# The replicated loads of dt and du: issued by ScalarE behind the last exp of a d, not by the sync engine

## What was changed

The two loads for a d leave the sync engine's program and are issued by ScalarE: for the first two d of a chunk ahead of its loop, for d+2 right behind the sixth exp of d. The waits are the same, on all exps of the d two before (`exp`) and on its `wb` (`w`). The buffers, sizes and access patterns stay as they are.

```diff
-    def q_rep(q, dd):
+    def a_rep(a, dd):
         c, d = dd // DH, dd % DH
         if dd >= 2:
-            q.wait_ge(s["exp"], 6 * (dd - 1))
-            q.wait_ge(s["w"], 2 * (dd - 1))
-        q.dma_start(out=sl(dtr, (dd % 2) * TN, TN),
+            a.wait_ge(s["exp"], 6 * (dd - 1))
+            a.wait_ge(s["w"], 2 * (dd - 1))
+        a.dma_start(out=sl(dtr, (dd % 2) * TN, TN),
                     in_=AP(g_dt.tensor, (c * DH + d) * H * TN,
                            [[0, 8], [TN, 16], [1, TN]])
                     ).then_inc(s["rdt%d" % (dd % 2)], 16)
-        q.dma_start(out=sl(dur, (dd % 2) * TN, TN),
+        a.dma_start(out=sl(dur, (dd % 2) * TN, TN),
                     in_=AP(g_du.tensor, (c * DH + d) * H * TN,
                            [[0, 8], [TN, 16], [1, TN]])
                     ).then_inc(s["rdu%d" % (dd % 2)], 16)
...
 def sync_program(q):
...
         for c in range(NC):
-            dt_stored(q, 2 * c + 2)
-            q_rep(q, c * DH)
...
             for j in range(NJ):
-                if j % NT == 0 and j // NT + 1 < DH:
-                    q_rep(q, c * DH + j // NT + 1)
...
 def scalar_program(a):
...
+            dt_stored(a, 2 * c + 2)
+            a_rep(a, c * DH)
+            a_rep(a, c * DH + 1)
             for j in range(NJ):
                 a_exp(a, c, j)
+                if j % NT == 5 and j // NT + 2 < DH:
+                    a_rep(a, c * DH + j // NT + 2)
```

More of the change, by code:

```diff
@@ L395, in q_out_store @@
                         ).then_inc(s["xt_ld%d" % (o % 2)], 16)
-    def q_rep(q, dd):
-        c, d = dd // DH, dd % DH
-        if dd >= 2:
-            q.wait_ge(s["exp"], 6 * (dd - 1))
-            q.wait_ge(s["w"], 2 * (dd - 1))
-        q.dma_start(out=sl(dtr, (dd % 2) * TN, TN),
-                    in_=AP(g_dt.tensor, (c * DH + d) * H * TN,
-                           [[0, 8], [TN, 16], [1, TN]])
-                    ).then_inc(s["rdt%d" % (dd % 2)], 16)
-        q.dma_start(out=sl(dur, (dd % 2) * TN, TN),
-                    in_=AP(g_du.tensor, (c * DH + d) * H * TN,
-                           [[0, 8], [TN, 16], [1, TN]])
-                    ).then_inc(s["rdu%d" % (dd % 2)], 16)
     def q_ystore(q, c, blk):
@@ L907, in a_exp @@
                      func=AF.Exp, scale=col(C_A + ti)).then_inc(s["exp"], 1)
+    def a_rep(a, dd):
+        c, d = dd // DH, dd % DH
+        if dd >= 2:
+            a.wait_ge(s["exp"], 6 * (dd - 1))
+            a.wait_ge(s["w"], 2 * (dd - 1))
+        a.dma_start(out=sl(dtr, (dd % 2) * TN, TN),
+                    in_=AP(g_dt.tensor, (c * DH + d) * H * TN,
+                           [[0, 8], [TN, 16], [1, TN]])
+                    ).then_inc(s["rdt%d" % (dd % 2)], 16)
+        a.dma_start(out=sl(dur, (dd % 2) * TN, TN),
+                    in_=AP(g_du.tensor, (c * DH + d) * H * TN,
+                           [[0, 8], [TN, 16], [1, TN]])
+                    ).then_inc(s["rdu%d" % (dd % 2)], 16)
     def a_carry(a, c, j):
```

## The program it belongs to

```python
dt = softplus(einsum('blhr,dr->blhd', dt_x, dt_proj_w) + dt_proj_b)
A = -exp(A_log)
def step(h, inp):
    dt_t, b_t, c_t, u_t = inp
    a_bar = exp(dt_t[..., None] * A[None, :, None, :])
    h = a_bar * h + (dt_t * u_t)[..., None] * b_t[:, :, None, :]
    y_t = einsum('bhds,bhs->bhd', h, c_t)
    return (h, y_t)
...
y = y @ out_proj_w.T + out_proj_b
x1 = residual + y
h2 = rmsnorm(x1, norm2_w)
mlp = silu(h2 @ gate_w.T) * (h2 @ up_w.T) @ down_w.T
...
return x + (x1 + mlp) * silu(ffn_quantized(xn))
```

## The kernel as it stood

| what | value |
|---|---|
| time, median of 3 runs | 5961.43 us (5952.74 to 5978.49) |
| profiled execution: its own time, span of its slowest core | 5959.92 us, 5958.4 us |
| DVE busy | 5125.7 us (86%) |
| POOL busy | 3429.9 us (58%) |
| PE busy | 3038.1 us (51%) |
| ACT busy | 2767.8 us (46%) |
| queue of the sync engine's transfers (q1) | 551.96 MB, 38.0% of 16 engines' span |
| scan hb (L1143), two groups of 768 | 1755.7 + 1706.8 us |
| wb (L1126), 512 of them | 964.7 us |

### One profiled run, no edit

How to read it: one execution, slowest core, us unless ns; L and a number is a source line. 1 busy time by engine, 2 the same in 40 slices (tenths; PEclk the granted TensorE clock), 3 DMA queues, 4 the chain that set the end, 5 groups by cost and what they waited for, 6 DMA issues and landing times.

```text
span 5958.4 us, 50339 instructions; the slowest of 8 cores (5922.2 to 5958.4 us)
## 1 busy us (share of the span) xinstructions
PE 3038.1 (51%) x9743; PEld 1088.3 (18%) x9936; DVE 5125.7 (86%) x3161; ACT 2767.8 (46%) x4009; POOL 3429.9 (58%) x1660
## 2 busy tenths in 40 slices
PE   2443353533356556354546556444446656533388
PEld 1211111200012122121112212111112212100033
DVE  1269988899899999999989999999979999999733
ACT  4546565544433333656544444656643343334321
POOL 2036665677666656657556666666645666677600
PEclk9665665755577777566777866576677666555588
DMA  7544556421244344343344444344344344212244
GB/s 109 101 124 88 94 119 84 120 60 47 51 104 99 111 101 110 77 105 83 83 118 96 124 97 113 79 95 92 80 115 97 101 113 104 74 47 51 64 159 149
DMA packets 300015, 571.96 MB, mean 96 GB/s; under 512 B 59520, under 2 KB 116992, under 8 KB 299072
## 3 DMA queue, kind: packets, MB, share of 16 engines
q1 hardware_dynamic: 298432, 551.96, 38.0%
q0 software_dynamic: 1280, 16.78, 2.8%
HBM read 502.57 MB, written 99.63 MB: 101 GB/s over the span
## 4 chain that ended last, share of the span: by engine, by line
DVE 42%; issue 19%; PE 13%; ACT 11%; DMA 9%; POOL 3%; SPq 1%; DVEq 1%; ACTq 0%; POOLq 0%
DVE hb L1143 32%; DVE wb L1126 7%; ACT pa L906 4%; PE pg L615 4%; PE pg L602 4%; POOL mb L1249 3%; DMA dur<-g_du 2%; DMA wst<-g_op 2%; DMA g_xn<-fa 2%; PE pg L556 1%; PE pg L626 1%; DMA g_du<-ba 1%; PE pg L543 1%; DMA wst<-g_pw 1%; DMA wst<-g_bcw 1%
## 5 line engine op out<-in xcount | busy, mean ns | idle before, releaser
L1249 POOL TENSOR_TENSOR mb<-hb,bcl 128x1024 bf16<-128x1024 f32 x1536 | 3287.2, 2143 | 2166.4 <-DVE wb L1126 1709.7
L906 ACT ACTIVATE pa<-dtr,cols 128x1024 f32<-128x1024 f32 x1536 | 1714.6, 1117 | 2483.7 <-DVE hb L1143 2456.1
L639 PE MATMUL py<-mb,sel 128*128 128x512 bf16 x3005 | 1209.8, 517 | 1716.2 <-POOL mb L1249 1432.6
L1143 DVE TENSOR_TENSOR_SCAN hb<-pa,cy,wb 128x1024 f32<-128x1024 f32 x768 | 1755.7, 2329 | 0.7 <-DVE wb L1126 0.4
L1143 DVE TENSOR_TENSOR_SCAN hb<-pa,wb 128x1024 f32<-128x1024 f32 x768 | 1706.8, 2268 | 7.2 <-ACT cy L912 4.4
L1126 DVE TENSOR_TENSOR wb<-dur,bcl 128x3072 bf16<-128x3072 bf16 x512 | 964.7, 1884 | 91.6 <-DMA dur<-g_du 91.5
L639 PEld LDWEIGHTS py<-mb,sel 128*128 128x128 bf16 x3072 | 287.4, 110 | 2537.4 <-issue 2469.9
L602 PE MATMUL pg<-ba,wst 128*128 128x512 bf16 x2007 | 617.6, 473 | 210.3 <-DVE fa L1078 196.1
L615 PE MATMUL pg<-ba,wst 128*128 128x512 bf16 x1005 | 322.8, 490 | 159.8 <-DVE fa L1092 152.3
L556 PE MATMUL pg<-ba,wst 128*128 128x512 bf16 x1251 | 334.8, 418 | 128.3 <-ACT fa L852 68.6
L602 PEld LDWEIGHTS pg<-ba,wst 128*128 128x128 bf16 x2048 | 232.5, 116 | 593.4 <-issue 538.0
(11 more groups left out here) (95 smaller groups left out, 2280.3 us busy)
## 6 DMA issues: line engine op xcount, KB each, us to landing
dtr<-g_dt SPq DMA_DIRECT2D x256, 512.0 KB
dur<-g_du SPq DMA_DIRECT2D x256, 256.0 KB
wst<-g_gu SPq DMA_DIRECT2D x128, 512.0 KB, 9.2
wst<-g_dn SPq DMA_DIRECT2D x64, 512.0 KB, 3.7
wst<-g_bcw SPq DMA_DIRECT2D x96, 256.0 KB, 4.3
fa<-x SPq DMA_DIRECT2D x32, 512.0 KB, 8.2
g_xn<-fa SPq DMA_DIRECT2D x32, 512.0 KB, 14.7
wst<-g_pw SPq DMA_DIRECT2D x64, 256.0 KB, 8.8
```

Source lines behind the costliest of these rows:

```text
L639: i = t.matmul(out=sl(py, hf * 512, 512), lhsT=sl(sel, d8 * 128, 128), rhs=sl(mb, (J % 4) * TN + hf * 512, 512), start=first, stop=last, s ...
L906: a.activation(out=sl(pa, (J % 2) * TN, TN), in_=sl(dtr, (dd % 2) * TN, TN), func=AF.Exp, scale=col(C_A + ti)).then_inc(s["exp"], 1)
L1143: v.tensor_tensor_scan(out=sl(hb, (J % 3) * TN, TN), data0=sl(pa, (J % 2) * TN, TN), data1=sl(wb, (g % 2) * 3072 + (j % 3) * TN, TN), init ...
L1249: g.tensor_tensor(out=sl(mb, (J % 4) * TN, TN), in0=sl(hb, (J % 3) * TN, TN), in1=sl(bcl, ((c % 2) * 12 + 6 + ti) * TN, TN), op=ALU.mult). ...
```

## On the chip

Change in run time: +0.41%.

The changed kernel took 5976.42 us (median of 20 runs, 5952.92 to 6005.26) against 5946.66 us for the kernel before in the same measurement (20 runs). The ratio is 1.0041, with a 95% interval of 1.0023 to 1.0059: slower by about 24 us by the ratio (the medians differ by 29.8 us). The profiled execution's slowest core spans 5984.8 us.

What follows compares the result with a forecast made beforehand. The prediction took VectorE to bound the kernel inside the loop, busy 86% of the span. Its terms summed as 5961 - 35 - 10 + 25 = 5941 us, with a range of 5890 to 6005 us eight times in ten.

Steps and rivals of the forecast that it cites:

- the exp is hardly late: In the loop on ScalarE: a pair of issues takes 1.18 us, an exp is done 1.2 us early, so little delay.
- the room between two exps: On ScalarE in the loop: an exp takes 1.12 us, a scan 2.33 us, so an exp is done 1.2 us early.
- 302 us: ScalarE time added by two issues for each d, 256 x 2 x 0.59 us; some 25 us was to reach VectorE.
- way to the slower side: ScalarE's long issues hold up scans: 16 us, plus 100 us for a third of the added issue time; sum 6032 us.
- within half a per cent: Whole kernel: the case of a time within 0.5% of the kernel before, chance 0.41; 5941 us at its faster edge.
- The gain in the waits for `du`: VectorE's waits, nearly all in chunk 0: of 91.5 us, 35 to 40 us removable; 35 us taken off.
- The gain from a freer sync engine: The sync engine loses its wait for the exps, so weight loads go out somewhat earlier: 10 us taken off.

## Afterwards

### Why the prediction was wrong

**Main cause.** The forecast was a small gain, to 5941 us from 5961; measured was a loss, ratio 1.0041 (1.0023 to 1.0059). While GpSimd's casts of weights (transfers that convert f32 to bf16) run in the first of the four chunks (chunk 0), an issue of the load of `du` is held for 10 to 19 us one to four times on a core, whichever engine makes it. On the sync engine a hold makes later loads late; on ScalarE it also stops the exps, the carries (the last column of a scan, copied by ScalarE for a later scan) and the norms' steps that VectorE needs next. VectorE's waits for carries in that chunk rose from 2.7 to 34.3 us and those for norms from 6.7 to 27.2 us, means over the cores, 52 us together; against that stand 18 us less of waiting for `du` and 11 us less for its stores. With ScalarE issuing only in the first chunk the kernel kept the loss (1.0038, 1.0019 to 1.0058); with ScalarE issuing only in the other three it was faster than before (0.9979, 0.9962 to 0.9995). With the casts moved ahead of the loop the long holds were gone, and the first chunk was no longer than with the sync engine (1225.5 against 1231.3 us). So the casts' share of that chunk was 37 us with the sync engine issuing (1268.6 to 1231.3 us) and 60 us with ScalarE (1285.5 to 1225.5 us).

**The step that failed: the exp is hardly late.** The prediction priced an issue on ScalarE by its ordinary length, 0.59 us, found that a pair fits into the room between two exps, and let a tenth to a twelfth of 302 us, 25 us, reach VectorE. The ordinary length was right (0.58 us in the median), but it hid the tail. The ordinary issues nearly fit: in chunks 1 to 3 VectorE waited 0.8 us for exps and nothing for carries, and 13 us more for norms (11.6 to 24.7 us). The larger damage, the 52 us in chunk 0, came mostly from a handful of issues. Their length stood in the row that gave the price, as its largest value of 16.4 us. The prediction named that value as its way to the slower side, but only once, and as an addition to a third of the 302 us. Kept to chunk 0, the change cost 0.38%, some 23 us of 5942. The measured time lies inside the stated range (5890 to 6005 us) and within half a per cent, to which 0.41 was given; the direction was wrong.

**The gain in the waits for `du`.** Some 35 us were to be saved in chunk 0, on the ground that the sync engine was held there by other transfers ahead of a load. 18 us were saved in it (52.7 to 34.7 us), and 11.8 us in the whole kernel (98.7 to 86.9 us, means over the cores). The ground was only partly right: with the casts out of the way the same loads, still by the sync engine, left 20.6 us of waiting, so it was the casts more than the engine's order. A load waits beside a cast whichever engine issues it: in one hold on ScalarE no packet of the load of `dt` began for some 18 us after its issue. In the starts of chunks 2 and 3, where the forecast had no change, the waits rose by about 4 us each (12.8 to 16.8, 12.6 to 16.3).

**The gain from a freer sync engine.** 10 us were counted, and the direction was right. VectorE's waits for TensorE's projections, whose weights the sync engine now loads earlier, fell from 36.7 to 11.9 us between 1660 and 5600 us, those for the stores of `du` in chunk 0 from 11.9 to 0.9. Most of it came back: 10 us as waits for loads of `xn`, besides the 13 us for norms and 6 us more for `du` (46.0 to 52.2). All of VectorE's waits in chunks 1 to 3 fell by 7.7 us (233.2 to 225.5), and these chunks became 12.3 us shorter (4007.2 to 3994.9). The kernel that keeps ScalarE out of chunk 0 is faster by about as much, 0.21%; how that gain divides is not shown.

**Two queues, the same engines.** The Trainium skill, DMA: Bandwidth & Descriptors, section "Issuing engines are not separate DMA queues", says that transfers from any engine end on the same 16 DMA engines and interleave there, and that starting them from several engines saves only the sequencer's time, which is usually small beside the transfer. That the engines are the same agrees: the loads on another queue were held as before, up to 17.49 us by the sync engine and 18.91 us by ScalarE, over the eight cores. The interleaving did not show during one hold on ScalarE: for 21 us the cast's packets had 98.5% of the 16 engines' time, and no packet of ScalarE's queue began. The "usually small" is no guide there either: one issue took 18.45 us against 0.58 us in the median.

**What stays open.** Why some casts keep the DMA engines for 20 us and more and others land in 6 us is not shown, nor by what the second issue has to wait until the load ahead of it moves. In the profiled executions 6 us more were spent ahead of the loop and 8 us more behind it, though little or nothing of either part's work was changed. Behind the loop the cores of either kernel differ by over 20 us among themselves (304 to 343 us with the change, 305 to 329 us before). Chunk 0 of the kernel with ScalarE only in chunks 1 to 3 took 1257.9 us, against 1268.6 us before with the same order of work in it; so differences of some 10 us between stages of single profiled executions are not to be leaned on, and what is said of the whole change rests on the timed ratios.

### What to carry to other kernels

Price a transfer's issue by its longest value too, and by when that falls, not by its median alone: the engine that issues is held for as long as the issue is. An engine in whose order something is due within a few microseconds is a poor place for a transfer while another queue keeps the DMA engines, as GpSimd's casts did here, even if its share of busy time is low; put it there only in the stretches where issues stay short. Here that meant the sync engine in chunk 0 and ScalarE behind it.

### What the runs showed of the hardware that was not expected

GpSimd's casting transfers can lengthen the issue of transfers on other queues: beside them an issue of `du` took up to 18.91 us by ScalarE and 17.49 us by the sync engine (the longest on any core of the changed kernel and of the kernel before), with the casts moved ahead of the loop at most 4.4 us on any core, with a median of 0.6 us in all cases. While one such hold lasted, sixteen 32 KB packets of one cast took 98.5% of the time of the 16 DMA engines, and no packet of the held queue began. Two queues in place of one did not help.

Where `dt` and `du` were issued as a pair on ScalarE, it was the second, `du`, that was held: in the hold shown, `dt` just ahead of it took 0.60 us. On the sync engine other issues were held beside casts as well, in the kernel before a load of `x` for 11.35 us and one of `dt` for up to 7.69 us. Even without casts an issue there can take several us: 7.6 us for a load of `x` with the casts ahead of the loop.
